# Six of sixteen token tiles computed in pairs by Strassen's seven products

## What was changed

Tiles 0 to 9 are computed as before. Tiles 10 to 15 are taken in three pairs. The two tiles are the rows of a 2x2 block matrix, the halves of the inner dimension its columns; the weights of a chunk are another 2x2 block matrix, with gate and up as its columns. For four of the five chunks (the shared one and three of the basis ones) the four results of a pair of tiles come from seven products p1 to p7 in the Strassen-Winograd form, of 6 matmuls each, in place of eight; the fifth chunk is multiplied in the plain way. Sums of blocks that feed several results are copied from one PSUM bank to another or to SBUF by ScalarE, and two sums per chunk are added by VectorE. The sums of the left blocks are made for each pair by VectorE, split, and transposed by two transfers.

The sums and differences of the weight blocks (16 units, four a chunk) are made in tiles 3 to 8, three a tile: the blocks are loaded again, GpSimd subtracts, ScalarE makes the high part and VectorE the low part, and the unit is stored in DRAM. In the tiles 10 to 15 the units are read back into a ring of six buffers, each of 512 KB, once for every pair. The gate and the up weights of a chunk now share one scale. The loading and scaling of the context of later tiles comes earlier, its scaling moves from GpSimd to ScalarE, the transposed x has two buffers, and the last tile's tail is reordered around the seven products.

```diff
...
+    T0 = 10
+    LEAD = T0 - 1
+    SUPERS = (TILES - T0) // 2
+    QUADS = PAIRS
+    HK = KC // 2
+    UNIT = HK * CW
     CHUNKS = 2 + 2 * (PAIRS + 1)
...
+            return {3: 2, 6: 3}.get(t, 0)
+        T_FIRST, T_ALL = 3, 4 * QUADS
+        def unit_at(t, slot):
+            n = 3 * (t - T_FIRST) + slot
+            return n if 0 <= n < T_ALL else None
...
+            def store_unit(n):
+                sp.wait_ge(t_lo_done, n + 1)
+                sp.dma_start(t_units[4 * (n // 4) + KINDS[n % 4]], t_out[n % 3]).then_inc(t_stored[n % 3], 16)
...
+            def load_unit(u):
+                kind, q = UNITS[u]
+                if u < RING:
+                    sp.wait_ge(t_lo_done, T_ALL)
+                    for i in range(3):
+                        sp.wait_ge(t_stored[i], 16 * out_uses(i, T_ALL))
+                else:
+                    was, at = UNITS[u - RING]
+                    sp.wait_ge(P_FULL[was], at + 1)
+                sp.dma_start(pieces[u % RING], t_units[4 * (q % QUADS) + T_OF[kind]]).then_inc(ring_in[u % RING], 16)
...
+                sp.wait_ge(sums_hi_done, s + 1)
+                sp.dma_start_transpose(sumsT[s % 2][HI], sums16[HI]).then_inc(sumsT_in[HI], 16)
+                sp.wait_ge(sums_lo_done, s + 1)
+                sp.dma_start_transpose(sumsT[s % 2][LO], sums16[LO]).then_inc(sumsT_in[LO], 16)
...
+            def make_unit(n):
...
+                    pool.wait_ge(t_in[j], (32 if j == 0 else 16) * (q + 1))
+                wait_at(pool, t_made, n)
+                if j == 0:
+                    nc.gpsimd.tensor_tensor(b11, b12, b11, ALU.subtract).then_inc(t_made, 1)
+                elif j == 1:
+                    nc.gpsimd.tensor_tensor(b12, b22, b12, ALU.subtract).then_inc(t_made, 1)
+                elif j == 2:
+                    nc.gpsimd.tensor_tensor(b22, b22, b11, ALU.subtract).then_inc(t_made, 1)
+                else:
+                    nc.gpsimd.tensor_tensor(b21, b21, b22, ALU.subtract).then_inc(t_made, 1)
             pool.wait_ge(made, 6)
...
+                m = chunk(q - 1)
+                act.wait_ge(t_made, n + 1)
+                wait_scale(act, m)
+                if n % 3 == 2:
+                    act.wait_ge(att_full, KC * NB)
+                elif n < 2:
+                    wait_ready(act, 10)
+                wait_at(act, t_stored[n % 3], 16 * out_uses(n % 3, n))
+                nc.scalar.activation(t_out[n % 3][:, 0:UNIT], src, ACT.Copy, scale=w_scale[:, m:m + 1]
+                                     ).then_inc(t_hi_done, 1)
+            def seed(G):
...
+            def seed(G):
+                g, s = G % QUADS, G // QUADS
+                act.wait_ge(p1_full, G + 1)
+                if g == 0:
+                    act.wait_ge(silu_done, (PAIRS + 1) * T0 + 2 * s)
+                elif g == 1:
+                    act.wait_ge(up_read, (PAIRS + 1) * T0 + 2 * s)
+                else:
+                    act.wait_ge(silu_b, G - 1)
+                nc.scalar.copy((gate_ps, up_ps)[G % 2][1][:], gate_ps[0][:]).then_inc(seeded, 1)
...
+            def keep_s5(G):
+                act.wait_ge(p5_full, G + 1)
+                wait_at(act, part_two[1], G - 1)
+                nc.scalar.copy(s5[G % 2], up_ps[0][:]).then_inc(s5_kept, 1)
+            def keep_sw(G):
+                act.wait_ge(p6_full, G + 1)
+                wait_at(act, part_two[0], G)
+                nc.scalar.copy(s_w, (gate_ps, up_ps)[G % 2][1][:]).then_inc(sw_kept, 1)
...
+            def product(ps, s, left, right, start, done):
+                m = 0
+                for k in range(HK):
+                    for a, w in HI_LO:
+                        mm = nc.tensor.matmul(ps[:], left(s, a, k), right(w, k), start=start and m == 0, stop=m == 3 * HK - 1,
+                                              skip_group_check=not start)
+                        m += 1
+                mm.then_inc(done, 1)
...
+            def p1(G):
+                g, s = G % QUADS, G // QUADS
+                if g == 0:
+                    for h in (HI, LO):
+                        pe.wait_ge(zT_in[h], 16 * (T0 + 2 * s - 1))
+                    pe.wait_ge(silu_done, (PAIRS + 1) * T0 + 2 * s - 1)
+                else:
+                    pe.wait_ge(silu_a, G)
+                if s == SUPERS - 1 and g == QUADS - 1:
+                    pe.wait_ge(silu_done, use(LAST - 1, PAIRS - 1) + 1)
+                product(gate_ps[0], s, a11, weight_block(chunk(g - 1), 0), True, p1_full)
+            def p5(G):
+                g, s = G % QUADS, G // QUADS
+                if g == 0:
+                    for h in (HI, LO):
+                        pe.wait_ge(sumsT_in[h], 16 * (s + 1))
+                    pe.wait_ge(up_read, (PAIRS + 1) * T0 + 2 * s - 1)
+                else:
+                    pe.wait_ge(up_a_sum, G)
+                if s == SUPERS - 1 and g == QUADS - 1:
+                    pe.wait_ge(up_read, use(LAST - 1, PAIRS - 1) + 1)
+                product(up_ps[0], s, left_sum(0), unit(5, G), True, p5_full)
+            def p6(G):
+                pe.wait_ge(seeded, G + 1)
+                product((gate_ps, up_ps)[G % 2][1], G // QUADS, left_sum(2), unit(6, G), False, p6_full)
+            def p2(G):
+                pe.wait_ge(seeded, G + 1)
+                product(gate_ps[0], G // QUADS, a12, weight_block(chunk(G % QUADS - 1), 1), False, p2_full)
+            def p3(G):
+                pe.wait_ge(s5_kept, G + 1)
+                product(up_ps[0], G // QUADS, left_sum(3), weight_block(chunk(G % QUADS - 1) + 1, 1), False, p3_full)
+            def p7(G):
+                pe.wait_ge(sw_kept, G + 1)
+                product((gate_ps, up_ps)[G % 2][1], G // QUADS, left_sum(1), unit(7, G), False, p7_full)
+            def p4(G):
+                g, s = G % QUADS, G // QUADS
+                if g == 0:
+                    for h in (HI, LO):
+                        pe.wait_ge(zT_in[h], 16 * (T0 + 2 * s))
+                pe.wait_ge(up_b_sum, G + 1)
+                product((gate_ps, up_ps)[G % 2][1], s, a22, unit(4, G), False, p4_full)
...
+            for s in range(SUPERS):
+                a, b, c, d, e, f = (T0 + 2 * s + i for i in (0, 1, 2, 3, -2, -1))
+                front = c < TILES
+                G = QUADS * s
+                p1(G)
+                p5(G)
+                p6(G)
+                route(b)
+                if s > 0:
+                    down(e)
+                p2(G)
+                p3(G)
+                p7(G)
+                p1(G + 1)
+                turn_weight(a)
+                p5(G + 1)
+                coefs(a)
+                down(f)
+                turn_weight(b)
+                p4(G)
+                p6(G + 1)
+                coefs(b)
                 if front:
-                    pair(t, 3, third)
-            half_pair(0)
-            shared_down()
+                    attend(c, 0)
+                p2(G + 1)
+                if front:
+                    attend(c, 1)
+                p3(G + 1)
+                p7(G + 1)
+                p1(G + 2)
+                if front:
+                    attend(c, 2)
+                p5(G + 2)
+                if front:
+                    attend(c, 3)
+                p4(G + 1)
+                p6(G + 2)
+                if front:
+                    attend(d, 0)
+                p2(G + 2)
+                if front:
+                    attend(d, 1)
+                p3(G + 2)
+                p7(G + 2)
+                if front:
+                    p1(G + 3)
+                    attend(d, 2)
+                    p5(G + 3)
+                    attend(d, 3)
+                    p4(G + 2)
+                    p6(G + 3)
+                    p2(G + 3)
+                    p3(G + 3)
+                    p7(G + 3)
+                    plain(a, 0)
+                    p4(G + 3)
+                    route(c)
+                    plain(a, 1)
+                    plain(b, 0)
+                    plain(b, 1)
+                else:
+                    shared_down()
+                    plain(a, 0)
+                    p4(G + 2)
+                    plain(a, 1)
+                    p1(G + 3)
+                    p5(G + 3)
+                    p6(G + 3)
+                    p2(G + 3)
+                    p3(G + 3)
+                    p7(G + 3)
+                    half_pair(0, lambda: p4(G + 3))
             turn_sum(0)
             half_pair(1, lambda: turn_sum(1))
             turn_sum(2)
+            down(LAST - 1)
             down_last(0)
             down_last(1)
@@ -1236,10 +1847,8 @@
                 ch = Chain(dve, ctx_mask, CTX_MASKS, c)
                 if c < 2:
                     dve.wait_ge(ctx_scaled_dve, c + 1)
-                elif c < 2 * NB:
+                else:
                     dve.wait_ge(ctx_scaled_act, c - 1)
-                else:
-                    dve.wait_ge(ctx_scaled_pool, c - 2 * NB + 1)
                 if c >= 2:
...
+                two = slice(max(first, 1), end)
```

(171 more changed lines are left out.)

744 lines of the change are left out of this document (569 added, 175 removed).

## The computation

```python
def xattn(x, weight):                       # weight is ctx_2048
    xq = quant_dequant_act_1x128(x)         # float8_e4m3fn, one scale per 128
    wq = quant_dequant_weight_128x128(weight)
    return jnp.einsum('emk,enk->emn', xq, wq)

def ffn(x, ...):                            # H=512, I=256, K=8, E=128, TOPK=4
    xt = x.reshape(T, H)
    probs = jax.nn.softmax(xt @ w_router, axis=-1)
    topk_p, topk_idx = jax.lax.top_k(probs, TOPK)
    topk_w = topk_p / (jnp.sum(topk_p, axis=-1, keepdims=True) + EPS)
    gate = (xt @ w_gate).reshape(T, K, I)
    up = (xt @ w_up).reshape(T, K, I)
    basis = jax.nn.silu(gate) * up
    p = amplitudes[..., 0] ** 2 + amplitudes[..., 1] ** 2
    mix = p / (jnp.sum(p, axis=-1, keepdims=True) + EPS)
    mixed = jnp.einsum('tek,tki->tei', mix[topk_idx], basis)
    down = jnp.einsum('tei,ih->teh', mixed, w_down)
    coeff = topk_w * expert_scale[topk_idx]
    out = jnp.einsum('teh,te->th', down, coeff)
    shared = jax.nn.silu(xt @ shared_w_gate) * (xt @ shared_w_up) @ shared_w_down
    return (out + shared).reshape(B, S, H)

x = x + xattn(_layernorm(x), ctx_2048)
x = x + ffn(_layernorm(x), ...)
```

## The kernel as it stood

| | before |
|---|---|
| median of 3 runs | 575.15 us (575.04 to 575.36) |
| the profiled execution, its time / its span | 575.0 us / 573.2 us |
| PE busy | 533.3 us (93%) |
| DVE busy | 397.1 us (69%) |
| ACT busy | 235.5 us (41%) |
| POOL busy | 202.3 us (35%) |
| granted TensorE clock | full (1.0) |

### One profiled run, no edit

How to read it: one execution, slowest core, us unless ns; L and a number is a source line. 1 busy time by engine, 2 the same in 40 slices (tenths; PEclk the granted TensorE clock), 3 DMA queues, 4 the chain that set the end, 5 groups by cost and what they waited for, 6 DMA issues and landing times.

```text
span 573.2 us, 7855 instructions
## 1 busy us (share of the span) xinstructions
PE 533.3 (93%) x2576; PEld 254.2 (44%) x2576; DVE 397.1 (69%) x1123; ACT 235.5 (41%) x345; POOL 202.3 (35%) x236
## 2 busy tenths in 40 slices
PE   0269999989899999999999999999999999999997
PEld 0134444434444444444444444444444444444445
DVE  6998899898875777777574777776664747463322
ACT  4679886427243342433333332423234333423210
POOL 2521153626714134735314134735223141311111
PEclk9999999999999999999999999999999999999999
DMA  8724522022423123222123211223211301111110
GB/s 280 288 92 146 184 92 34 14 48 59 68 58 109 30 48 82 56 55 55 42 52 101 53 42 28 56 55 56 55 38 28 65 27 31 46 27 38 29 38 18
DMA packets 68184, 39.05 MB, mean 68 GB/s; under 512 B 55216, under 2 KB 55984, under 8 KB 68144
## 3 DMA queue, kind: packets, MB, share of 16 engines
q1 hardware_dynamic: 68144, 38.56, 25.8%
HBM read 21.24 MB, written 4.19 MB: 44 GB/s over the span
## 4 chain that ended last, share of the span: by engine, by line
PE 70%; DVE 9%; POOL 3%; issue 3%; ACT 2%; DMA 1%; SPq 1%; DVEq 0%; POOLq 0%; ACTq 0%
PE up L1032 28%; PE gate L1032 28%; PE even L1062 9%; DVE x L1307 2%; PE odd L1014 1%; DVE gate_up L1524 1%; PE even L954 1%; PE odd L954 1%; DVE down_lo L1524 1%; DVE part L1399 1%; DVE ctx_m L1229 1%; ACT down_hi L677 0%; POOL ctx_q L565 0%; POOL hid L603 0%; DVE hid L1391 0%
## 5 line engine op out<-in xcount | busy, mean ns | idle before, releaser
L1032 PE MATMUL gate<-gate_up,zT_hi 128*128 128x512 f16 x592 | 176.1, 379 | 0.4 <-ACT silu L746 0.4
L1032 PE MATMUL up<-gate_up,zT_hi 128*128 128x512 f16 x592 | 176.1, 379 | 0.0
L746 ACT ACTIVATE silu<-gate,w_back 128x512 f32<-128x512 f32 x74 | 50.6, 685 | 183.0 <-PE gate L1032 182.4
L1032 PE MATMUL up<-gate_up,zT_lo 128*128 128x512 f16 x296 | 112.2, 379 | 0.0
L1032 PE MATMUL gate<-gate_up,zT_lo 128*128 128x512 f16 x296 | 112.2, 379 | 0.0
L1032 PEld LDWEIGHTS gate<-gate_up,zT_hi 128*128 128x128 f16 x592 | 57.8, 100 | 66.1 <-ACT silu L746 0.9
L1399 DVE SCALAR_TENSOR_TENSOR part<-up,coef,silu 128x256 f32<-128x256 f32 x126 | 55.0, 478 | 44.0 <-PE up L1032 39.3
L1032 PEld LDWEIGHTS up<-gate_up,zT_hi 128*128 128x128 f16 x592 | 57.1, 98 | 63.3
L606 POOL TENSOR_TENSOR hid<-hid,part 128x256 f32<-128x256 f32 x47 | 34.5, 733 | 133.5 <-DVE part L1399 133.4
L590 POOL TENSOR_TENSOR gain<-var,minus_half 128x1 f32<-128x1 f32 x16 | 8.8, 548 | 130.6 <-DVE neg_mean L1321 130.6
L1032 PEld LDWEIGHTS up<-gate_up,zT_lo 128*128 128x128 f16 x296 | 29.0, 98 | 34.9
(11 more groups left out here) (211 smaller groups left out, 816.1 us busy)
## 6 DMA issues: line engine op xcount, KB each, us to landing
ctx_in<-in_ctx SPq DMA_DIRECT2D x16, 256.0 KB, 4.0
x_in<-in_x SPq DMA_DIRECT2D x16, 256.0 KB, 2.9
out<-y_out SPq DMA_DIRECT2D x15, 256.0 KB, 2.2
stage<-in_L_ffn_w_gate SPq DMA_DIRECT2D x2, 1024.0 KB, 7.9
stage<-in_L_ffn_w_up SPq DMA_DIRECT2D x2, 1024.0 KB, 5.0
stage<-in_L_ffn_shared_w_gate SPq DMA_DIRECT2D x1, 1024.0 KB, 8.1
stage<-in_L_ffn_shared_w_up SPq DMA_DIRECT2D x1, 1024.0 KB, 9.1
ctx_qT<-in_L_ffn_w_up SPq DMA_DIRECT2D x1, 1024.0 KB, 12.7
```

The source lines that it names most:

```text
L746: nc.scalar.activation(silu[:, k % 2, :], gate_ps[k % 2][:], ACT.Silu, scale=w_back[:, n:n + 1] if t else 1.0 / LN_GAIN).then_inc(silu_don ...
L1032: mm = nc.tensor.matmul(ps[:], zT[a][:, t % 2, kc, :], wgu[:, n - 1 + i, w, kc, :], start=(m == 0), stop=(m == 3 * KC - 1))
```

## Measured

Run time went up by 3.5%.

| | before | after |
|---|---|---|
| median, same chip | 575.25 us (575.04 to 575.52, 4 runs) | 594.87 us (594.14 to 596.82, 4 runs) |
| ratio to before | | 1.0346 (95% interval 1.0318 to 1.0374) |
| the profiled execution, its time / its span | 575.0 us / 573.2 us | 596.82 us / 595.0 us |
| PE busy | 533.3 us | 524.5 us |
| DVE busy | 397.1 us | 455.7 us |

The kernel is 19.6 us slower, where 10 us less were predicted. TensorE is busy 8.8 us less, and still the span is 21.8 us longer.

What follows compares the result with a forecast made beforehand. The prediction took TensorE to bound the kernel where the change acts. 575.15 - 15.5 (matmuls removed) + 4 (waits for VectorE) + 1.5 (shared scales) gave 565.0 us, range 560.5 to 571.5.

Steps and rivals of the forecast that it cites:

- TensorE bounds the kernel: In the last 213 us TensorE waits only 1.3 us, so matmuls removed there come off the time unless new waits appear.
- 72 matmuls less: Three pairs by four chunks by 6 matmuls removed, at 0.216 us apiece, were to save 15.5 us.
- the waits that I read: TensorE's waits for other engines in the last 213 us before the change: 1.3 us in all, at the end.
- VectorE in the tiles 10 to 15: VectorE's added sums there were to cause small TensorE waits of 0.3 to 0.6 us, one to two microseconds a pair.
- the term of 4 us: Total expected TensorE waits for VectorE over the three pairs of tiles 10 to 15: 4 us added.
- VectorE's load: In the pairs, chunk sums and left sums on top of existing work: about 45 of a pair's 57 us busy.
- The units of tiles 3 to 8: Making weight units there was to cost each engine a few microseconds a tile, where there is room.
- the sum: The forecast's total over the kernel: 575.15 - 15.5 + 4 + 1.5 = 565 us.
- The shared scales: In the first 120 us, a reduction added to each weight group was to cost 1.5 us.
- The strongest way to a slower kernel: VectorE late in all twelve chunks, each stalling TensorE 1.6 us: about 579 us; slower by over 0.2% had chance 0.05.

## Looking back

### Why the prediction was wrong

The main cause: to feed the seven products, sixteen weight units are made in tiles 3 to 8, on GpSimd, ScalarE and VectorE, and this work delays VectorE's attention adds there, for which TensorE's down projection waits (8.4 us in four tiles from 160 to 345 us, 2.4 with this work cut, and 0.2 in the kernel before). With the work of 13 of the 16 units cut on all three engines (the subtractions of all 16) the kernel took 579.7 us in place of 594.9, so it costs 15.2 us; with GpSimd's 16 subtractions alone cut it took 583.7 us, so 11.2 of them hang on the subtractions. The work of 16 units added to the kernel before, without transfers, cost 10.4 us (585.4). A second loss stands beside it: tiles 1 to 9 stay 9.6 us longer (384.4 against 374.9 us to the start of tile 10) even with the units' work cut. By TensorE's waits most of that is tile 9, which has the attention of two tiles, and the tiles with the context's work at its new places; 0.9 us of it is no loss, only the attention matmuls of tile 11 done earlier. This was read from the traces and not tested by a run, and the units' transfers, which all the runs with cuts keep, may have a part in it.

Point by point:

- TensorE bounds the kernel, and 72 matmuls less are worth 15.5 us: right as a size. TensorE's pitch stayed at 0.216 us where it ran at full clock. It bounds the kernel only as long as the others keep up, and the waits that I read were taken from the last 213 us, while the new work was put into the tiles before.
- VectorE in the tiles 10 to 15 causes one to two microseconds of waits a pair, 4 us in all: near for the steady pair, too low in all. The second pair takes 60.1 us (461.96 to 522.07, the latter from the last twelve matmuls' start at 519.48 and their pitch) against 63.1 for two plain tiles; it saves 3.0 of 5.2 us, and TensorE's recorded waits in it are 1.6. The first pair has more (4.7 us of recorded waits, and a stretch at half clock), the last one and the tail 3.2 us of recorded waits, 1.8 of them a new wait in the tail, where before had 1.1. So from tile 10 on 4.3 us of the 15.5 were left, and the term of 4 us measured 11.2 (0.9 more if tile 11's attention is counted where it was). VectorE's load was added up wrongly, without harm: two plain tiles (20.9 x 63.1 / 35 = 37.7 us), 5.6 for the sums of the products and 8 for the left sums make 51 and not 45; measured it was 47.1 of 60.1 us, as the left sums took 2.9 (four of 0.42 and one of 1.23).
- "The units of tiles 3 to 8 cost each engine a few microseconds a tile where there is room": this is the main step that failed. It was said without a price, and no term of the sum stood for it; it measured 15.2 us. The room on VectorE was real in sum (108.5 us busy in the 158.8 us from tile 3's down projection to tile 8's) and absent where it counted: from the mixing of the last tile through the attention to the down projection VectorE works through one nearly solid list, and whatever lengthens that list comes out on TensorE. And the room on GpSimd (59.8 us in 158.8) was not free, because its instructions stop VectorE's.
- Nothing in the sum stood for two tiles' attention, quantising and normalising packed into tile 9, ahead of the first pair. TensorE waits there 5.6 us after (4.5 with the units' work cut), and 0 to 0.4 us in any tile from 4 to 9 of before.
- The shared scales cost 1.5 us in the first 120 us: not seen. The first down projection starts at 112.24 us after and 112.54 before.
- The strongest way to a slower kernel was named as VectorE falling behind in every chunk of tiles 10 to 15, to 579 us. The kernel was slower still, but by another way: VectorE fell behind, in tiles 3 to 9.
- Nothing in the sum stood for TensorE's clock. It was full all through the profiled run of before; after, it drops to half of full rate, 2.4 to 1.2 GHz, three times, behind waits of 2.7, 4.2 and 2.2 us in tile 4, tile 7 and the first pair, and the mean granted clock of 0.985 to 0.991 means 5 to 9 us lost (0.009 x 595 = 5.4 us in the profiled run). With the units' work cut it is 0.997, 1.7 us, and only the drop in the first pair is left. So part of the 15.2 us, 3.7 in the profiled runs, is the clock's answer to the waits.

### What to carry to other kernels

Work hidden in idle time has to be priced in the chain of each tile that gets it, and not by the idle share: find the list of operations that the bounding engine waits for, and count what is added to it, what runs beside it on an engine that can stop it, and what is queued ahead of its inputs. A saving in one part that needs preparation in another should be summed over both: here 15.5 us of matmuls, of which 4.3 were left by the waits and the half clock around them, were bought with 15.2 us for the preparation and 9.6 more ahead of the new products. When a cost hangs on one engine's instructions, cut that engine's part alone before explaining it: here the low parts on the busiest engine cost 2.0 us, and the subtractions on a nearly idle one 11.2.

### What the runs showed of the hardware

VectorE and GpSimd stop each other instruction by instruction. A 128x512 mask on VectorE that takes 0.43 us took 2.45 beside a 2.34 us GpSimd subtraction and ended just after it (305.21 and 304.93 us); a 128x1 product that takes 0.15 us took 0.91 and up to 1.85. It goes both ways: one of GpSimd's 128x256 additions takes 1.70 us in place of 0.72 where it meets a 1.27 us low part of VectorE (from 294.45 us). The attention adds, which read one operand from PSUM, stayed at 1.11 to 1.13 us for four beside the subtractions.

```profile
294.61 1.70 POOL L829 TENSOR_TENSOR hid<-hid,part 128x256 f32<-128x256 f32 x1 [2.29 <-DVE part L2008]
296.39 0.73 POOL L831 TENSOR_TENSOR hid<-hid,part 128x256 f32<-128x256 f32 x1
```

The Trainium skill, "SBUF — State Buffer", section "Who interferes with whom", says so: VectorE contends with GpSimd in a two-port mode or with two inputs from SBUF, and "Whoever issues first gets the shared pair for the whole instruction; the other **fully blocks**". The traces agree, with the durations above; and with the subtractions in four pieces the longest instance of hs_lo, the low part of the hidden layer, fell from 2.59 to 1.46 us, while the kernel's time did not fall (595.9 and 594.9 us).

TensorE's clock was at full rate up to the waits of 2.73 us (at 203.02) and 4.21 us (at 308.04), and dropped behind them, and again in the first pair behind one of 2.16 us (at 404.57). Length alone does not tell: behind waits of 2.88 us (at 157.64) and 2.43 us (at 289.92) it stayed at full rate. The six matmuls at 203.02 took 2.48 us in place of 1.47, the next six 2.17 in place of 1.46, 1.7 us more together.

```profile
203.02 2.48 PE L1496 MATMUL even<-down_hi,hT_hi 128*128 128x512 f16 x6 [2.73 <-DVE x L1916]
205.29 2.17 PE L1496 MATMUL even<-down_lo,hT_hi 128*128 128x512 f16 x6
207.30 1.46 PE L1496 MATMUL even<-down_hi,hT_lo 128*128 128x512 f16 x6
```

The stretches 200 to 220 and 300 to 320 us show a mean of 0.91, a loss of 0.09 x 20 = 1.8 us each. The Trainium skill, "TensorE: Matmul & The Clock Gate", section "Terms", puts the penalty of a throttled stretch at its length times the share of pulses missing; the product is taken that way here, and the 1.7 us by which the twelve matmuls at 203.02 were longer agree.
